# GpSimd's gathers of inverse counts and of U's row table: unrolled, with indices read from the table itself

### What is the reference?

```python
def _rgcn_conv(x, src, dst, etype, W, root, b):      # L0, used twice; 8 relations
    seg = dst * num_rel + etype
    sums = segment_sum(x[src], seg)
    cnt = segment_sum(ones, seg)
    mean = sums / maximum(cnt, 1.0)[:, None]
    return einsum('nri,rio->no', mean, W) + x @ root + b
# L1: the same mean with 34 relations, then the GCN
h = maximum(layernorm(x), 0.0)
x = x + L0(h, edge_type_8)
x = x + L1(maximum(layernorm(x), 0.0), edge_type_34)
x = x + L2(...)
x = x + L3(...)
```

### Which lines change?

The loops over the 84 gathers of inverse counts and over the 84 look-ups become straight code. An indirect DMA inside a loop took its indices from the small buffer ixb, into which GpSimd copied six columns of ix for each batch; now each gather names its column of ix. The copies, their semaphore pool_idx, the extra increments of pool_nop and the buffer are gone. The casts of the look-ups' results (urow_out), the waits on w_done, and the number and sizes of the transfers stay.

```diff
--- before.py
+++ after.py
@@ -148,7 +148,6 @@
         grp = sb("grp", [P, NT // GB], I32)
         ix_f = sb("ix_f", [P, 3, NT])
         ix = sb("ix", [P, 4, NT], I32)
-        ixb = sb("ixb", [P, GU], I32)
         wgt = sb("wgt", [P, 2, NT])
         oh_d = sb("oh_d", [P, 2, P], F16)
         oh_s = sb("oh_s", [P, 2, NP], F16)
@@ -198,7 +197,7 @@
 
         S = {n: sem(n) for n in (
             "x_in edges_in dve_nop w64_in consts vec_ok ln_var ln_std ln_h hT_tp hT_hi hT_lo "
-            "w_hi w_lo steps evac pool_idx pool_nop msg_oh agg_pe acc_out "
+            "w_hi w_lo steps evac pool_nop msg_oh agg_pe acc_out "
             "srt_rs srt_ps srt_rhs srt_mm srt_tab cnt_oh cnt_pe k_inv kinv_st w_pr w_done "
             "key_ok key_tp ov_ok urow_st urow_ok u_zero l_oh l_pe l_ix h_st lix_ok hc_tp hc_hi hc_lo "
             "v_in v_hi v_lo v_mm v_ev "
@@ -461,12 +460,6 @@
             pool.iota(iota16[:], [[1, NP + 1]], base=0, channel_multiplier=0, allow_small_or_imprecise_dtypes=True).then_inc(S["consts"], 1)
             pool.iota(iota128[:], [[P, EC]], base=0, channel_multiplier=0, allow_small_or_imprecise_dtypes=True).then_inc(S["consts"], 1)
 
-            def indices(table, it, j, k):
-
-                pool.tensor_copy(ixb[:, j:j + GB], ix[:, table, ds(GU * it + j, GB)]).then_inc(S["pool_idx"], 1)
-                pool.wait_ge(S["pool_idx"], NT // GB * k + 2 * it + j // GB + 1)
-                pool.sem_inc(S["pool_nop"], 1)
-
             def gathers(phase):
 
                 table = (0, 0, 3)[phase]
@@ -478,43 +471,32 @@
 
             pool.wait_ge(S["srt_tab"], 1)
             pool.wait_ge(S["kinv_st"], 16)
-            with pool.Fori(0, NT // GU) as it:
-                for j in range(GU):
-                    if j % GB == 0:
-                        pool.wait_ge(S["w_done"], 2 * it + j // GB + 1)
-                        indices(2, it, j, 0)
-                    pool.indirect_dma_start(out=kgat[:, j, :], out_offset=None, in_=kinv_d,
-                                            in_offset=bass.IndirectOffsetOnAxis(ap=ixb[:, j:j + 1], axis=0)).then_inc(k_in[j // GB], 16)
+            for t in range(NT):
+                if t % GB == 0:
+                    pool.wait_ge(S["w_done"], t // GB + 1)
+                pool.indirect_dma_start(out=kgat[:, t % GU, :], out_offset=None, in_=kinv_d,
+                                        in_offset=bass.IndirectOffsetOnAxis(ap=ix[:, 2, t:t + 1], axis=0)).then_inc(k_in[t // GB % 2], 16)
             pool.wait_ge(S["w_done"], NT // GB + 2)
             for g in range(NG):
                 pool.wait_ge(u_st[g], 16 * (ST_C1 + 2 * R0))
             gathers(0)
 
             pool.wait_ge(S["urow_st"], 16)
-            def urow_out(it, j):
-
-                pool.wait_ge(k_in[j], 16 * GB * it + 16 * GB * (NT // GU + 1))
-                pool.tensor_copy(ix[:, 3, ds(GU * it + GB * j, GB)], urow_g[:, GB * j:GB * (j + 1)]).then_inc(S["urow_ok"], 1)
-
-            def lookup(it, first):
-                for j in range(2):
-                    indices(1, it, GB * j, 1)
-                    if not (first and j == 0):
-                        pool.wait_ge(S["urow_ok"], 2 * it + j - 1 + 1)
-                        pool.sem_inc(S["pool_nop"], 1)
-                    for k in range(GB * j, GB * (j + 1)):
-                        pool.indirect_dma_start(out=urow_g[:, k:k + 1], out_offset=None, in_=urow_d,
-                                                in_offset=bass.IndirectOffsetOnAxis(ap=ixb[:, k:k + 1], axis=0)).then_inc(k_in[j], 16)
-                    if j == 1:
-                        urow_out(it, 0)
-                    elif not first:
-                        urow_out(it - 1, 1)
-            pool.sem_inc(S["urow_ok"], 1)
-            lookup(0, True)
-            with pool.Fori(1, NT // GU) as it:
-                lookup(it, False)
-            urow_out(NT // GU - 1, 1)
-            pool.wait_ge(S["urow_ok"], NT // GB + 1)
+            def urow_out(b):
+
+                pool.wait_ge(k_in[b % 2], 16 * GB * (NT // GU + b // 2 + 1))
+                pool.tensor_copy(ix[:, 3, GB * b:GB * (b + 1)], urow_g[:, GB * (b % 2):GB * (b % 2 + 1)]).then_inc(S["urow_ok"], 1)
+
+            for b in range(NT // GB):
+                if b >= 2:
+                    pool.wait_ge(S["urow_ok"], b - 1)
+                for k in range(GB):
+                    pool.indirect_dma_start(out=urow_g[:, GB * (b % 2) + k:GB * (b % 2) + k + 1], out_offset=None, in_=urow_d,
+                                            in_offset=bass.IndirectOffsetOnAxis(ap=ix[:, 1, GB * b + k:GB * b + k + 1], axis=0)).then_inc(k_in[b % 2], 16)
+                if b:
+                    urow_out(b - 1)
+            urow_out(NT // GB - 1)
+            pool.wait_ge(S["urow_ok"], NT // GB)
             pool.wait_ge(S["ov_ok"], 1)
             for g in range(NG):
                 pool.wait_ge(u_st[g], 16 * (ST_C2 + 2 * R0))
```

### Where does the old version spend its time?

The page is one execution under the profiler, slowest core; times in us unless marked ns, Lnnn a source line. Parts: engine busy times, 40 slices in busy tenths (PEclk is TensorE's granted clock), DMA queues, the critical chain, the costliest instruction groups (busy, mean ns, idle before and its releaser), DMA issues.

```text
span 2492.3 us, 34116 instructions
## 1 busy us (share of the span) xinstructions
PE 2077.8 (83%) x10546; PEld 1775.5 (71%) x10547; DVE 1187.2 (48%) x2113; ACT 695.6 (28%) x899; POOL 565.0 (23%) x586
## 2 busy tenths in 40 slices
PE   3999879989997599969999999967989756667875
PEld 3999876568786495568999999964566656636775
DVE  5841222244432262245555555432233689546995
ACT  1222210012221020024445545531010255213553
POOL 0001765600007606602222222104620000000000
PEclk9999889989999699979999999988989857875555
DMA  3556557824444138836778877857840022001211
GB/s 107 154 186 176 147 142 243 268 93 146 143 150 143 44 108 264 264 114 189 262 262 258 265 257 256 266 189 242 265 126 7 8 90 82 18 23 43 64 64 52
DMA packets 206670, 385.13 MB, mean 155 GB/s; under 512 B 19347, under 2 KB 174373, under 8 KB 206590
## 3 DMA queue, kind: packets, MB, share of 16 engines
q1 hardware_dynamic: 173934, 253.16, 31.1%
q0 software_dynamic: 31216, 128.89, 16.8%
q10 hardware_dynamic: 1440, 1.97, 0.2%
HBM read 295.56 MB, written 88.39 MB: 154 GB/s over the span
## 4 chain that ended last, share of the span: by engine, by line
PE 65%; DVE 15%; issue 7%; DMA 5%; another core or an unknown queue 3%; ACT 2%; DVEq 1%; SPq 0%; ACTq 0%; POOL 0%; POOLq 0%
PE ps L1557 40%; PE ps L1465 13%; DMA arena<-in_L_gnn_W_rel 2%; DVE arena L1247 2%; DVE arena L1270 2%; DVE arena L1278 1%; PE ps L1757 1%; PE ps L1683 1%; PE ps L1570 1%; PE ps L1724 1%; PE ps L1450 1%; PE ps L1448 1%; PE ps L1409 1%; PE ps L1772 1%
## 5 line engine op out<-in xcount | busy, mean ns | idle before, releaser
L1557 PE MATMUL ps<-w_hi,hT_hi 128*128 128x384 f32 x2172 | 771.2, 355 | 65.6 <-issue 21.0
L1557 PE MATMUL ps<-w_hi,hT_lo 128*128 128x384 f32 x2172 | 743.2, 342 | 5.2 <-issue 5.1
L1557 PE MATMUL ps<-w_lo,hT_hi 128*128 128x384 f32 x2172 | 743.8, 342 | 4.3 <-issue 4.1
L1557 PEld LDWEIGHTS ps<-w_hi,hT_hi 128*128 128x128 f32 x2172 | 421.9, 194 | 80.9 <-issue 43.9
L1557 PEld LDWEIGHTS ps<-w_lo,hT_hi 128*128 128x128 f32 x2172 | 421.3, 194 | 7.5 <-issue 7.2
L1557 PEld LDWEIGHTS ps<-w_hi,hT_lo 128*128 128x128 f32 x2172 | 420.2, 193 | 4.9 <-issue 4.7
L1465 PE MATMUL ps<-arena,onehot 128*128 128x512 f32 x1008 | 339.6, 495 | 30.4 <-issue 16.2
L1465 PEld LDWEIGHTS ps<-arena,onehot 128*128 128x128 f32 x1008 | 190.2, 192 | 180.3 <-issue 168.6
L476 POOL DMA_INDIRECT arena<-U,ix x252 | 249.7, 991 | 219.8 <-PE ps L1465 95.2
L1724 PE MATMUL ps<-R,arena 128*128 (+2 forms) x1000 | 212.0, 395 | 61.9 <-ACT arena L735 61.7
L1724 PEld LDWEIGHTS ps<-R,arena 128*128 128x128 f32 x1000 | 202.4, 306 | 78.2 <-issue 75.4
(11 more groups left out here) (226 smaller groups left out, 2126.7 us busy)
## 6 DMA issues: line engine op xcount, KB each, us to landing
arena<-in_L_gnn_W_rel SPq DMA_DIRECT2D x74, 1152.0 KB, 5.6
U<-arena SPq DMA_DIRECT2D x292, 192.0 KB
arena<-in_L_gnn_W SPq DMA_DIRECT2D x36, 1152.0 KB
U<-z SPq DMA_DIRECT2D x28, 864.0 KB
arena<-terms_d SPq DMA_DIRECT2D x42, 320.0 KB, 3.9
arena<-rows_d SPq DMA_DIRECT2D x21, 320.0 KB, 3.7
arena<-in_L_gnn_root SPq DMA_DIRECT2D x4, 1152.0 KB
arena<-U,ix POOLq DMA_INDIRECT x252
```

The source lines that it names most:

```text
L1557: ins = pe.matmul(acc, l, r[:, j, kt, :], start=(n == 0), stop=(n == 3 * KT - 1))
```

### How fast was the old version?

| | |
|---|---|
| median of 3 executions | 2496.12 us (2494.39 to 2505.89) |
| the profiled execution: its time, its span | 2494.09 us, 2492.3 us |
| TensorE (PE) busy | 2077.8 us, 83% |
| VectorE (DVE) busy | 1187.2 us, 48% |
| ScalarE (ACT) busy | 695.6 us, 28% |
| GpSimd (POOL) busy | 565.0 us, 23%, 586 instructions |
| chain that ended last | PE 65%, DVE 15%, issue 7%, DMA 5% |
| mean granted clock of TensorE | 0.874 of full speed |

### Did it help?

Change in run time: +2.4%.

| | before | after |
|---|---|---|
| median | 2496.4 us (10 runs, 2484.32 to 2505.89) | 2557.07 us (10 runs, 2546.77 to 2564.82) |
| ratio after / before | | 1.024, 95% interval 1.0216 to 1.0264 |
| span of the profiled execution | 2492.3 us | 2562.3 us |
| TensorE busy | 2077.8 us | 2073.0 us |
| GpSimd busy | 565.0 us | 546.0 us |

The kernel is slower by 61 us, although GpSimd does 19 us less work and the other engines' busy times differ by under 5 us. The page of the changed kernel: engine totals, the chain, the two groups of written-out gathers (out<-in, count | busy, mean ns | idle before, by what).

The account below looks back on a forecast made before the run. It took GpSimd's two streams to be off the path, their followers waiting for TensorE and VectorE. 20 us off GpSimd would take 0 to 2 us off the span: 2494 us, range 2482 to 2505.

Parts of the forecast that it names:

- What GpSimd saves: In the inverse-count gathers and the look-ups: without its copy each of 14 seams per stream gives back about 0.7 us.
- The sum of 20 us off GpSimd: Some 10 us from the 14 copies among the inverse counts and another 10 us from the 14 among the look-ups.
- Whether GpSimd is on the path: Behind both streams: the next gathers wait 15.16 us for TensorE and 52.00 us for VectorE, so earlier ends only lengthen waits.
- the term of 0 to 2 us off the span: Whole kernel: of 20 us saved on GpSimd, only 0 to 2 us would shorten the span.
- What the earlier finish would collide with: Row gathers of 384 KB, up to 10 us earlier, beside weight loads and last stores of U: a few microseconds either way.
- The other side that it named: Counts ending earlier also ease ScalarE's stall, behind which TensorE waits: about 2480 us; chance of faster 0.11.
- ScalarE's stall of 8.92 us: ScalarE's wait, read as for something outside the profile's engines, with TensorE waiting behind it; 8.92 us.

### Why was the prediction wrong?

It forecast 2494 us and no change beyond half a per cent; the kernel took 2557.07 us, 2.4% more (ratio 1.0216 to 1.0264).

**The main cause.** The 28 copies of indices, with their waits, were also the pauses in two streams of 84 small gathers each. Without them GpSimd issues a gather every 1.25 us, up to 36 in a row, and during that time TensorE's signals that a product is finished reach ScalarE late: the longest delay from the last matmul of a product to ScalarE's copy of it grew from 17.5 to 68.4 us beside the look-ups and from 13.7 to 38.9 us beside the counts. TensorE has two accumulators for these products and stands until the copy frees one; over the look-ups it worked 32.0 of 108.8 us instead of 80.5 of 122.7. With the copies and their waits put back into the same straight code the time was that of before (ratio 0.9994, 0.9966 to 1.0022). With indices straight from the table and no copies, but each batch waiting until the last had landed, it was so too (0.9976, 0.9951 to 1.0001), and no copy beside either stream came more than 3.1 us behind its product. So neither the length of the code nor the place of the indices costs anything that can be measured; the missing gap does.

**It is not the stores.** ScalarE also waits for SyncE's stores, which empty the buffers it fills. Those were on time: the store issued at 826.44 in the middle of the gathers had its 144 packets through by 827.95, and SyncE's queue was then empty for 48 us while ScalarE stood until 875.51. ScalarE had checked the earlier store of the buffer it needed, and passed, at 825.88.

**What GpSimd saves.** The prediction took 0.7 us for each copy, from a start distance of 1.93 us at a seam against 1.25 us. For the price of a copy that was right: the look-ups took 109 us from first start to last end instead of 123, and the first six batches of counts had no seam at all. The sum of 20 us off GpSimd was not: behind the sixth batch the counts waited for VectorE, 46.5 us in all, and their stream took 151 us instead of 124. What was saved in the look-ups was worth nothing at the end, as forecast.

**Whether GpSimd is on the path.** It said that the row gathers behind the counts had 15 us of slack and those behind the look-ups 52 us, so that an earlier end only lengthens waits. As a statement on these waits it held (21.0 and 102.9 us afterwards). The step that failed is the one made from it: that an engine off the path can be made faster without harm. From it came the term of 0 to 2 us off the span; measured were 61 us more. It looked at who waits for the gathers' results, and not at what else goes on while they are issued. Both streams run beside stretches in which TensorE and ScalarE hand each other the accumulators, product by product, and that is what slowed down.

**What the earlier finish would collide with.** The prediction looked for a collision of the big row gathers, once they start earlier, with weight loads and stores, at a few microseconds. What met was the small gathers themselves, which move almost nothing (the DMA engines were 4% busy at 8 to 9 GB/s in the worst stretch), and the hand-over between TensorE and ScalarE, and it cost 61.

**The other side that it named** was the faster one: shorter counts would relieve ScalarE's stall of 8.92 us, as if such stalls came from the stream's length. They come from its density. The prediction also read that stall as a wait for something outside the profile's engines; the copy that stood there is one of a root product, and waits in the program for nothing but TensorE's count. The sign was in the trace before: from 800 to 900 us TensorE was busy 64 of 100 us, with ScalarE waiting up to 22.4 us, while the DMA engines were only 21 to 29% busy. A stall with idle transfers, exactly beside a stream of gathers, asks what the stream does to the others before it is made denser.

**How the loss divides.** With the gathers of counts alone written out the kernel was 1.0138 times as long as before (1.0106 to 1.0171); the look-ups make up the other 1.0%. In the traces the first message phase starts 30 us later, the second another 35 us.

**Pause or wait.** Four fills of a scratch buffer instead of each copy (0.53 and 0.66 us without a gather) left the ratio at 1.0238 (1.0206 to 1.0269); twelve smaller ones (0.80 and 0.93 us) gave 1.0128 (1.0047 to 1.0209); the copies (0.99 and about 1.1 us) 0.9994. The longer fills wait for nothing, so a pause alone gives something back, and the longest delay of a copy fell with it (68.4, 48.3 and 22.3 us beside the look-ups with no fills, four and twelve). Whether the rest is the last tenths of a microsecond or the wait in the copies stays open. A copy at every twelfth gather only gave 1.0171 (1.0146 to 1.0197), so how often the stream pauses counts as well.

**How a gather holds up TensorE** no run here takes apart; neither the number of gathers or of their landings nor the engine that issues them was changed. That TensorE's own instructions came 0.7 or 1.4 us apart inside a product, and that in both stretches the last two held copies were let go together, 5 and 9 us after GpSimd stopped issuing (284.7 to 289.5, 888.5 to 898.0), suggests one cause in or near TensorE's instruction flow; this is not shown. Bandwidth it is not, by the 4% above. The Trainium skill, page "DMA: Bandwidth & Descriptors", section "Queues, rings and completion order", has it that each DMA engine takes turns between its queues packet by packet, and that a transfer's semaphore increment lands only after every earlier write of that engine, across queues. The trace agrees with the first: a store got its 144 packets through in 1.5 us among the gathers. The second could make stores late, but they weren't, and TensorE's count is raised by a matmul and not by a transfer. The Trainium skill, page "Runtime: NRT & Kernel Launch", section "Instruction fetch mechanics", says that sequencers fetch their code over DMA queues of their own. Late code would fit matmuls that come one by one, but the trace doesn't bear it out: the only code packet from 806 to 876 us took 1.06 us, as the others do (median 0.96), and from 881 to 894 us, where TensorE was slow again, there was none.

### What carries over to other kernels?

A stream of indirect DMAs from GpSimd isn't free for the others when its results aren't awaited and its bytes are few: look what the other engines wait for in the same stretch, and whether their work was really not done by then, and treat a short copy or wait between batches as spacing before it is removed as waste. Where such a stream has slack, space it out on purpose: with each batch of look-ups waiting for the landing of the last, TensorE worked 134.0 of 157.5 us beside them, against 80.5 of 122.7. But only there: the same spacing of the counts, on which VectorE's weight splits queue up, made TensorE wait 47.6 us for the splits, and the whole came out at 0.9976.

### What did the runs show of the hardware that was not expected?

- Beside gathers of 128 elements of 4 bytes or of 128 rows of 168 bytes, one every 1.25 us, ScalarE took up a finished product of TensorE up to 68.4 and 38.9 us after its last matmul, with the DMA engines 4% busy beside the former; with a pause of 1.6 us or more at every sixth gather never more than 3.1 us.
- A store of 192 KB issued by SyncE in the middle of that stream had its packets through in 1.5 us. So the stream that held up TensorE's signals left the store alone.
- 0.5 us more or less at every sixth gather decides it: ratio 1.0238 with a pause of 0.53 to 0.66 us, 1.0128 with 0.80 to 0.93 us, 0.9994 with 0.99 to 1.1 us and a wait.
- TensorE pays twice: in the windows of 50 us beside the unspaced look-ups its mean granted clock was 0.57 and 0.53 of full speed, between its levels of 1.2 and 2.4 GHz and near the lower, against 0.67 and 0.73 before and 0.97 and 1.00 with the spaced look-ups.
